# The query product of layers 1 to 3 in two f32r parts, with GpSimd splitting the state

### What does this kernel compute?

```python
def block(h, p):
    r = retention(h, wkqv)            # q k^T, causal, row-normalized, times v
    m = (a * silu(gate)) @ w2 + b2    # a, gate = split(r @ w1 + b1)
    y = groupnorm(m) + h
    f = gelu(y @ wf1 + bf1) @ wf2 + bf2
    return layernorm(f + y)
```

### What was edited?

The query product of layers 1 to 3 is no longer one f32 product but three f32r products that add up in PSUM (`parts_product`, which the kernel already has): high weight part times high state part, low weight times high state, high weight times low state. GpSimd makes the weight parts once (`split_m`, after step 0). The state parts it makes in every step from 7 to 30, for the row of the step that follows (`split_h`): a copy to f32r and a subtraction, both over 128x512, into one pair of buffers. `split_h` stands behind `ln_pow` in GpSimd's step. TensorE waits for it (`hq_split`) ahead of the query product. Layer 0 keeps the f32 product.

```diff
--- before.py
+++ after.py
@@ -92,6 +92,9 @@
         gate_sb = sb("gate_sb", [P, E])
 
         q_sb = sb("q_sb", [P, S])
+        hq_h = sb("hq_h", [P, S], f32r)
+        hq_l = sb("hq_l", [P, S], f32r)
+        m_parts = sb("m_parts", [P, L - 1, 2, D], f32r)
         A_sb = sb("A_sb", [P, C, P])
         S_sb = sb("S_sb", [P, C - 1, H1])
         u_sb = sb("u_sb", [P, C, D])
@@ -208,6 +211,7 @@
         gn_chain, gn_var, gn_rstd, gn_affine = sem("gn_chain"), sem("gn_var"), sem("gn_rstd"), sem("gn_affine")
         gn_done, y_done, G_done = sem("gn_done"), sem("y_done"), sem("G_done")
         z_half, part_made = sem("z_half"), sem("part_made")
+        hq_high, hq_split = sem("hq_high"), sem("hq_split")
         uT_split, y_high, y_split = sem("uT_split"), sem("y_high"), sem("y_split")
         z_done, hg_done, htok_done, hT_done = sem("z_done"), sem("hg_done"), sem("htok_done"), sem("hT_done")
         xt_in = [sem(f"xt_in{i}") for i in range(RING)]
@@ -247,7 +251,8 @@
         LB = L * B
         LAG = 3
 
-        PARTS = [("w", 0), ("f1", 0)] + [("w", l) for l in range(1, L)] + [("f1", l) for l in range(1, L)]
+        PARTS = ([("w", 0), ("f1", 0)] + [("w", l) for l in range(1, L)] + [("m", l) for l in range(1, L)]
+                 + [("f1", l) for l in range(1, L)])
 
         def parts_made(what, l):
 
@@ -449,6 +454,20 @@
 
             def split_f1(l):
                 split(all_f1[:, l, :], f1_parts[:, l, 0, :], f1_parts[:, l, 1, :])
+
+            def split_m(l):
+                split(next_m[:, l, :], m_parts[:, l - 1, 0, :], m_parts[:, l - 1, 1, :])
+
+            def split_h(n):
+
+                if not B <= n < LB:
+                    return
+                pool.wait_ge(hT_done, n - B + 1)
+                need(pool, pe_q, n)
+                pool.tensor_copy(hq_h[:, :], hT[:, n % B, :]).then_inc(hq_high, 1)
+                pool.wait_ge(hq_high, n - B + 1)
+                pool.tensor_tensor(hq_l[:, :], hT[:, n % B, :], hq_h[:, :], ALU.subtract)\
+                    .then_inc(hq_split, 1)
 
             split_w(0)
             pool.wait_ge(f1_in, 16)
@@ -499,6 +518,7 @@
                 scatter(l, t, 1)
                 if w := at(l, t, 2, B, LB):
                     ln_pow(w[0], w[1])
+                split_h(l * B + t + 1)
                 if first and t == B - 1:
                     split_f1(L - 1)
                 scatter(l, t, 2)
@@ -525,6 +545,8 @@
                     split_f1(0)
                     for l in range(1, L):
                         split_w(l)
+                    for l in range(1, L):
+                        split_m(l)
             for l in range(1, L):
                 for t in range(B):
                     step(l, t)
@@ -1245,7 +1267,13 @@
                     for c in range(C - 1):
                         last = mm(pair[:, 1, c * H1:(c + 1) * H1], tok(c)[:, 0:D], tok(c), start=True, stop=True)
                     last.then_inc(pe_S, 1)
-                    mm(pair[:, 0, :], next_m[:, li, :], hT[:, b, :], start=True, stop=True).then_inc(pe_q, 1)
+                    if first:
+                        mm(pair[:, 0, :], next_m[:, li, :], hT[:, b, :], start=True, stop=True).then_inc(pe_q, 1)
+                    else:
+                        if b == 0:
+                            pe.wait_ge(part_made, parts_made("m", li))
+                        pe.wait_ge(hq_split, n - B + 1)
+                        parts_product(pair[:, 0], m_parts[:, li - 1], slice(0, D), hq_h, hq_l, pe_q)
                     if start:
                         logits(L)
                 if w := at(l, t, 1, B, LB):
```

### What did one profiled run look like?

One profiled execution on the slowest core, in us unless ns is written; L12 is line 12 of the kernel. 1 busy time (PEld: TensorE's weight loads), 2 busy tenths in 40 slices (PEclk: granted clock), 3 DMA queues, 4 the chain that ended last, 5 costly groups with the idle time before them and its releaser, 6 DMA issues.

```text
span 512.4 us, 9849 instructions
## 1 busy us (share of the span) xinstructions
PE 475.0 (93%) x3147; PEld 395.4 (77%) x3147; DVE 384.8 (75%) x1348; ACT 253.7 (50%) x533; POOL 252.5 (49%) x279
## 2 busy tenths in 40 slices
PE   6999889999999999999999999999999999997472
PEld 5887666667888988898889888988888888675242
DVE  4768888878777786677777866777778777888766
ACT  4822434444566655555666555556665544453420
POOL 4520288887545445554454455544444555333341
PEclk9998999999999999999999999999999999999856
DMA  9999411112511111110111111201111000500202
GB/s 265 232 122 222 156 37 38 37 33 78 103 64 58 42 58 42 59 63 32 59 57 44 58 51 48 65 31 59 62 51 46 10 12 12 164 1 1 61 19 84
DMA packets 47345, 35.05 MB, mean 68 GB/s; under 512 B 13320, under 2 KB 38736, under 8 KB 47296
## 3 DMA queue, kind: packets, MB, share of 16 engines
q1 hardware_dynamic: 44496, 28.94, 22.1%
q0 software_dynamic: 2272, 4.71, 2.7%
q10 hardware_dynamic: 528, 0.79, 0.5%
HBM read 14.70 MB, written 9.42 MB: 47 GB/s over the span
## 4 chain that ended last, share of the span: by engine, by line
PE 67%; DVE 12%; POOL 10%; issue 6%; DMA 2%; ACT 2%; POOLq 0%; SPq 0%; DVEq 0%; ACTq 0%
PE bank L1221 9%; PE bank L1148 7%; PE bank L1132 7%; POOL x_slots L471 5%; PE pair L1290 4%; PE pair L1266 4%; PE bank L1303 4%; PE bank L1159 4%; PE pair L1248 4%; PE bank L1160 4%; PE bank L1161 3%; PE pair L1292 3%; PE pair L1246 3%; PE bank L1203 2%; PE bank L1219 2%
## 5 line engine op out<-in xcount | busy, mean ns | idle before, releaser
L483 POOL TENSOR_TENSOR zhat<-zhat,all_lg 128x512 f32<-128x512 f32 x31 | 43.9, 1418 | 88.1 <-PE bank L1193 74.2
L1221 PE MATMUL bank<-all_f,G_sb 128*128 128x128 f32 x512 | 76.8, 284 | 0.0
L651 ACT ACTIVATE y_sb<-bank,gn_bi,gn_sc 128x512 f32<-128x512 f32 x32 | 24.9, 778 | 104.3 <-DVE gn_bi L993 104.2
L1221 PEld LDWEIGHTS bank<-all_f,G_sb 128*128 128x128 f32 x512 | 70.9, 201 | 1.4 <-issue 1.4
L646 ACT ACTIVATE uT_h<-bank 128x512 fp32r<-128x512 f32 x32 | 19.1, 597 | 100.8 <-PE bank L1203 100.8
L426 POOL TENSOR_TENSOR ln_rs<-ln_ve,half_neg 128x4 f32<-128x4 f32 x32 | 33.1, 1033 | 42.0 <-DVE ln_ve L675 41.7
L1132 PEld LDWEIGHTS bank<-moe_w,h_T 128*128 128x128 f32 x312 | 39.5, 191 | 13.9 <-issue 13.9
L498 POOL TENSOR_TENSOR gn_rs<-gn_ve,half_neg 128x1 f32<-128x1 f32 x32 | 18.5, 577 | 58.5 <-DVE gn_ve L888 58.4
L563 ACT ACTIVATE h_T<-bank,w_t 128x128 f32<-128x128 f32 x156 | 44.5, 372 | 5.1 <-PE bank L1148 5.1
L518 POOL DMA_INDIRECT y_rows<-yt,slot_info x39 | 40.9, 1048 | 11.0 <-POOL yt L515 11.0
L631 ACT ACTIVATE G_sb<-bank,all_par 128x512 f32<-128x512 f32 x64 | 43.1, 694 | 5.2 <-PE bank L1184 2.8
(11 more groups left out here) (177 smaller groups left out, 1233.8 us busy)
## 6 DMA issues: line engine op xcount, KB each, us to landing
w_t<-moe_w SPq DMA_DIRECT2D x39, 258.0 KB, 2.4
x_slots<-moe_w SPq DMA_DIRECT2D x1, 2515.5 KB, 20.4
xt<-x_slots SPq DMA_DIRECT2D x39, 64.0 KB, 1.8
x_sb<-in_L_attn_x SPq DMA_DIRECT2D x8, 256.0 KB, 5.7
moe_w<-in_L_ffn_w SPq DMA_DIRECT2D x1, 2048.0 KB, 20.0
moe_w<-y_rows SPq DMA_DIRECT2D x8, 256.0 KB, 4.6
out<-moe_w SPq DMA_DIRECT2D x7, 256.0 KB, 2.4
all_f<-in_L_attn_Wf SPq DMA_DIRECT2D x2, 512.0 KB, 4.2
```

Of the source, the lines that this page charges most:

```text
L483: pool.tensor_tensor(zhat[:, b % 2, :, :], zhat[:, b % 2, :, :], all_lg[:, li, :].unsqueeze(1).broadcast_to([P, C, D]), ALU.mult)\
L1221: last = mm(bank[7][:, at_c], G_sb[:, k, at_c], all_f2[:, li, k, :], start=False, stop=k == 1)
```

### How fast was the old version?

| what | value |
|---|---|
| time, median of 3 runs | 518.02 us (513.66 to 518.25) |
| the profiled execution: time | 514.47 us |
| the profiled execution: span | 512.4 us |
| TensorE busy over the span | 475.0 us (93%) |
| GpSimd busy over the span | 252.5 us (49%) |
| chain that ended last | TensorE 67%, VectorE 12%, GpSimd 10% |
| from 272.40 to 287.20 us (one step) | TensorE 14.80, VectorE 10.85, GpSimd 7.42 us busy; granted clock 1.00 |
| from 455.00 to 470.00 us | TensorE 12.55 of 15.00 us busy; granted clock 1.00 |
| from 470.00 to 490.00 us | TensorE 12.38 of 20.00 us busy; granted clock 0.79 |

### What happened to the run time?

The edit cost 24.4% of the run time.

The changed kernel takes 643.61 us (median of 4 runs, 642.29 to 645.29) against 518.13 us before. The ratio is 1.244, with a 95% interval of 1.236 to 1.252: it is 24% slower, and 7.6 us above the top of the predicted range.

A forecast was written before the change was run, and what follows sets the result against it. The prediction took TensorE to bound the layers: 24 steps at 4.0 us of wait less 0.16 us of gain make 92 us more. It forecast 609 us, likely 590 to 636 us, with some 20 us of clock loss possible.

The forecast's parts named there:

- loss of clock: TensorE's granted clock falls as it is less busy: possibly some 20 us more, with the range wider upwards.
- The term of the delay: TensorE's query product waits for GpSimd's parts, made behind the power: about 4.0 us in each of 24 steps.
- the busy share: TensorE busy about 79% of a step; clock was 1.00 at 12.55 of 15.00 us, 0.79 at 12.38 of 20.00.
- The 3.8 us of gain: Query product: three f32r passes of about 0.70 us replace 0.86 us, gaining 0.16 us in each of 24 steps.
- TensorE bounds the kernel: In the layers, TensorE is busy for all 14.80 us of a full step, and the chain of waits lies on it.
- The way to the other side: Parts really ready a step earlier than read, so nothing waits: only the 3.8 us count, time 514 us.
- GpSimd has room: GpSimd is idle 3.99 us before its next product, room for the parts' work, but it comes too late.

### Why the loss was forecast, and why it was larger

The prediction held that TensorE bounds the later layers, that three f32r passes save 0.16 us per step (3.8 us in all), that GpSimd's parts come about 4.0 us too late in each of 24 steps, which makes +92 us, and that a loss of clock could add some 20 us; 609 us in all (518 and 92 us make 610), 590 to 636 us. Measured were 643.6 us, a ratio of 1.244. The direction and the wait were right. The loss of clock was mis-sized, and the gain came in a few steps only.

**The main cause: GpSimd makes the parts behind the power that ends its step, and TensorE needs them at the start of the next.** The parts are one step ahead by the row that they belong to, not by the time. The power depends on the last feed-forward product of TensorE's step, so the parts can't be ready when TensorE, which runs in order, asks for them: in the changed kernel it waited 89.6 us in 24 waits, 3.6 to 3.7 us in most steps and 4.6 us in the last three. The same work made as the first thing of GpSimd's step took 525.6 us against 515.8 us before, and the wait alone, with the f32 product of before behind it, took 644.2 us. So it is the place, and only to a small part the work.

**The term of the delay was right.** The estimate was 4.0 us, with 0.75 and 1.35 us for the cast and the subtraction; they took 0.60 and 1.26 us, and most stands lasted 3.6 us. With TensorE's stand filled by four throwaway products per step, so that the clock stayed up, the kernel took 602.2 us, 86.4 us above before, or 3.6 us per step. The forecast was 3.84 us net.

**The step that failed is the clock.** It was left out of the sum and allowed about 20 us at the range's upper end; it cost about 41 us, the difference between 643.6 us and 602.2 us with the stand filled, which is 1.7 us per step. The changed kernel's own trace says the same: TensorE worked 90.4 us at half clock in layers 1 to 3, which is 45 us lost, and a full step that kept its clock took 18.46 us, where most full steps took 20 to 21 us. The prediction went by the busy share: 12.55 of 15.00 us at a clock of 1.00 seemed near the 79% that it foresaw. The busy share alone misled: that stretch was 84% busy, and layers 1 to 3 of the changed kernel, at 82% (342.69 of 420 us), had a clock of 0.90. The longest single wait tells them apart: it was 1.7 us in that stretch of the kernel before; in the next one, from 470 to 490 us, it was 5.1 us, and there the clock was 0.79. In the changed kernel TensorE stood for 3.6 us or more in each step, and 22 of the 24 stands had a stretch at a granted clock of 0.50, begun in the stand or soon behind it. That the length of a single wait decides is read from these stretches; the run with the stands filled agrees, but it changed the busy share as well. The Trainium skill, in "TensorE: Matmul & The Clock Gate", section "HAM oscillation — how this bites in real kernels", describes a kernel that waits between its groups of matmuls and pays the slow clock anew in every group. This case's trace agrees, but for two of the 24 stands: the mean clock of layers 1 to 3 is 0.90 with the stands and 1.00 with them filled.

**The 3.8 us of gain came in a few steps only.** At full clock the passes follow each other every 0.23 us, as expected. With the f32 product and the same wait the kernel took 644.2 us, no more than the changed kernel's 643.6 us within the spread of either; but by the traces it lost some 4.6 us less to the clock, so this pair does not settle the gain. With the parts made early and the cast held back until VectorE's `ln_nb` (the layer norm's shifts, 128x4) was done, the gain shows in steps where no expert product follows soon behind the query product: 13.00 us in place of 13.17 us. Most full steps took about 14.86 us against about 14.81 us before. There TensorE comes to an expert product that needs ScalarE's `h_T`; it was there just in time before, and now waits for it. "TensorE bounds the kernel" was true of its busy time, but a second engine was level with it at that point, and a shorter query product gains nothing past it. VectorE's split of `y`, slowed from 0.68 to 0.87 us beside GpSimd's subtraction, takes a little more. This is read from the traces and not shown by a run.

**The way to the other side** (nothing waits, 514 us) was rightly given little weight for this change; the order of the work was as read. Even with the wait gone it would have been too low, for GpSimd's work is not free: made but not used, in the place of the change, it still cost 12.3 us (528.1 against 515.8 us). That GpSimd has room was true of its own time and overlooked what its operations do to VectorE's: the cast held `ln_nb` for 0.55 us in place of 0.16 us. With the parts made early and the cast begun only behind `ln_nb`, the whole change took 518.5 us against 517.2 us. In the changed kernel the collision hardly shows: its full step at full clock took 18.46 us, which is the 14.80 us of before and the standing.

### What carries over to other kernels?

When an engine makes something "one step ahead", follow the producer's own order back: behind which wait does it stand, and does that wait lead to work that the consumer does just before it asks? Cost such a wait twice, once as the standing (here 86 us) and once as TensorE's slow clock behind it (here 41 us), and look at the longest single wait in a stretch, not at the mean busy share alone. A shorter product pays only up to the next operand that another engine makes, so look how long ago that operand was ready. An engine's idle time is room only if its operations don't hold a neighbour's: place them between that neighbour's short, awaited operations.

### What did the runs show of the hardware?

VectorE's `ln_nb`, an operation on 4 columns that takes 0.16 us in the kernel before, lasted 0.55 us when GpSimd's cast of 512 columns had started 0.08 us earlier, and ended 0.02 us after the cast; with the cast moved 0.36 us later it took 0.16 us. VectorE's `zhat` operations, with one tensor operand, in PSUM, ran beside the subtraction at their usual mean of 0.41 us. The Trainium skill, in "SBUF — State Buffer", section "Who interferes with whom", states that a VectorE instruction with two SBUF inputs contends with a GpSimd instruction that reads SBUF, and that the order of issue decides which one blocks. The trace agrees for the cast: `ln_nb` has two SBUF inputs, came second, and ended with the cast. Two other overlaps were milder. VectorE's `y_l`, with two SBUF inputs of 512 columns, began 0.32 us before the subtraction ended and lasted only 0.19 us longer than alone. `y_sb`, of the same kind, ran wholly beside GpSimd's power of 4 columns in the kernel before and took 0.69 us, where `y_l` alone took 0.68 us.

More work on TensorE made the kernel faster: 96 products whose result is thrown away, 3.4 us of each stand, took 41 us off the changed kernel's 643.6 us, and the granted clock of layers 1 to 3 went from 0.90 to 1.00.
